# First pair of chunks: direct casts of eight gate-up slots, five stored down sums instead of seven, and another order of the down weights

### What does this kernel compute?

```python
# x: [32, 2048, 1024] float32; hidden 3072; 16 heads of 64; weights of the FFN are int32 in -127..127
xn = _layernorm(x, axis=-1)
# _L0_attn_ref: q, k, v = xn @ w.T per head; scores = (q k^T) * D, D = gamma_h ** (i - j) for i >= j, else 0
#               y = scores v; y = group norm over (time, head dim) of each head, * gn_w + gn_b; y @ wo.T
# _L0_ffn_ref:
gate = jnp.einsum('bsd,hd->bsh', x, wg)      # wg = w_gate / 127, x is xn here
up = jnp.einsum('bsd,hd->bsh', x, wu)
h = jax.nn.silu(gate) * up
return jnp.einsum('bsh,dh->bsd', h, wd)
# x + _L0_attn_ref(xn, ...) + _L0_ffn_ref(xn, w_gate, w_up, w_down)
```

### Which lines change?

- Gate-up weights of pair 0: slots 0 to 3 are still cast to `s_gu` in DRAM and loaded from there. Slots 4 to 11 (`DIRECT`) are cast from `wgu` straight into their ring slot by GpSimd's queue, slot j + 4 being issued in step j, after slot j is released.
- Down weights of pair 0: the second chunk takes the blocks in the order 4 to 7, 0 to 3 (`D_ORDER`), and blocks 4 to 7 stay in the ring from the first chunk, so four loads are gone. The layout of a block in DRAM and in the slot is changed (`_quads`, `d_block`).
- Down sums: five per block are stored instead of seven, in rows of 5 x 2 KB. The two that were negated copies are read from `s_d` in the later pairs instead; the signs of the sums and of the additions in `down_add` are turned for it. ScalarE's `negate` is gone. A ring slot of the later pairs (`n`) is now gathered from four blocks, in rows of 2 KB. There are three buffers for the sums instead of two.
- The asides of TensorE (small statistics products) move from the second to the sixth product of a step, and the wait for the previous step's h22 ahead of them is now taken only in the steps of `ASIDES` (2, 7, 11 of even pairs, 9 of odd ones), not in every step.

```diff
-COMBINED = ((0, 2, 4), (1, 3, 5, 6, 7))
-N_AT = {q: n for n, q in enumerate((0, 2, 4, 1, 3, 5, 6, 7))}
-N_BUF = (0, 0, 0, 1, 0, 1, 0, 1)
+D_ORDER = ((0, 1, 2, 3, 4, 5, 6, 7), (4, 5, 6, 7, 0, 1, 2, 3))
+COMBINED = ((0, 2, 4, 6), (5, 7, 1, 3))
+N_AT = {q: n for n, q in enumerate(COMBINED[0] + COMBINED[1])}
+N_BUF = (0, 1, 0, 1, 2, 0, 1, 2)
+N_COL = {1: 0, 2: 1, 4: 2, 5: 3, 6: 4}
+DIRECT = (4, 5, 6, 7, 8, 9, 10, 11)
+STAGED = tuple(w for w in range(12) if w not in DIRECT)
+ASIDES = ((2, 7, 11), (9,))
...
             if P == 0:
                 out += [("gu", 0, w) for w in range(NW)]
-                out += [("d", ch, q) for ch in range(2) for q in range(8)]
+                out += [("d", 0, q) for q in range(8)] + [("d", 1, q) for q in range(4)]
...
+            if key[0] == "gu" and key[2] in DIRECT:
+                landed[key] = (staged_gu[key[2]], 16)
...
+        for q in range(4, 8):
+            slot_of[("d", 1, q)], landed[("d", 1, q)] = slot_of[("d", 0, q)], landed[("d", 0, q)]
...
-        def n_buf(n):
-            return sums[:, 0:7168] if N_BUF[n] == 0 else ht(8, 14)
+        def n_parts(n):
+            if N_BUF[n] == 1:
+                return (xn[:, 4096:8192], sums[:, 5120:6144])
+            return (sums[:, 0:5120],) if N_BUF[n] == 0 else (ht(8, 10),)
...
+            elif kind == "d":
+                if a == 0 and b < 4:
+                    e.wait_ge(d_pe, b + 1)
+                else:
+                    at_ = D_ORDER[1].index(b)
+                    e.wait_ge(d_pe, 15 + (at_ + 1 if at_ < 7 else 15))
+                if a == 1 or b >= 4 or b in COMBINED[0]:
+                    e.wait_ge(nv_ev, 5 * (N_AT[b] + 1))
...
-                    src = dram["s_n"][2 * EXEC[b // 2] + b % 2]
+                    k, h = EXEC[b // 2], b % 2
+                    if k in N_COL:
+                        src = dram["s_n"][4 * h:4 * h + 4, :, 1024 * N_COL[k]:1024 * N_COL[k] + 1024]
+                    else:
+                        o = 3072 if k == 0 else 0
+                        src = dram["s_d"][4 * h:4 * h + 4, :, o:o + 1024]
+                    src = src.rearrange("q p n -> p q n")
+                    dst = dst.rearrange("p (q n) -> p q n", q=4)
...
+            def direct(w):
+                i = loads.index(("gu", 0, w))
+                wait_released(e, loads[i - R])
+                e.dma_start(out=ring[i % R][:].rearrange("p (a n) -> p a n", a=4),
+                            in_=dram["wgu"][w].rearrange("p (a n) -> p a n", a=4)).then_inc(staged_gu[w], 16)
...
-                        while 14 * staged < 16 * (u - 1):
+                        while 14 * staged < (len(STAGED) + 8) * (u - 1):
...
                         between(P, j)
+                        if P == 0 and j + 4 in DIRECT:
+                            direct(j + 4)
...
-            def negate(ch, q):
...
-                dst = dram["s_n"].rearrange("(k h) p (t n) -> p k h t n", h=2, t=4)[:, :, half, pos, :]
-                e.dma_start(out=dst, in_=n_buf(n).rearrange("p (k n) -> p k n", k=7)).then_inc(n_st[N_BUF[n]], 16)
+                o = 0
+                for t in n_parts(n):
+                    w = t.shape[-1]
+                    e.dma_start(out=dram["s_n"][q][:, o:o + w], in_=t).then_inc(n_st[N_BUF[n]], 16)
+                    o += w
...
                         combine(0, 4)
+                        combine(0, 6)
                         for i in range(8):
                             plain_add(0, i)
-                        for q in (1, 3, 5, 6):
-                            combine(1, q)
+                        combine(1, 5)
+                        combine(1, 7)
+                        e.wait_ge(gs_st[2], 128)
                         x_sums_late(1)
-                        combine(1, 7)
-                        e.wait_ge(n_st[0], 80)
+                        combine(1, 1)
                         x_sums_early(1)
+                        combine(1, 3)
                         for i in range(8):
                             plain_add(1, i)
...
-                            elif tile == 1 and w > 0:
+                            elif tile == 5 and w in ASIDES[0]:
                                 e.wait_ge(h_ev, 4 * w)
                                 l_done += aside(P, w)
...
-                            elif i == 1 and j > 0:
+                            elif i == 5 and j in ASIDES[P % 2]:
                                 e.wait_ge(h_ev, h_at(P, j - 1, 3))
                                 l_done += aside(P, j)
...
-    a = wT.reshape(k // 512, 4, 128, n).transpose(0, 2, 1, 3)
+    a = wT.reshape(k // 512, 2, 2, 128, 2, n // 2).transpose(0, 3, 2, 4, 1, 5)
```

More of the change, by code:

```diff
@@ L185, in build_nc @@
     dram["out"] = nc.dram_tensor("out", [BSEQ * NC4, 4, 128, C], F32, kind="ExternalOutput").ap()
-    for nm, n in (("s_a", 6), ("s_gu", NW), ("s_d", 8), ("s_n", 14)):
+    for nm, n in (("s_a", 6), ("s_gu", len(STAGED)), ("s_d", 8)):
         dram[nm] = nc.dram_tensor(nm, [n, 128, 4096], BF16, kind="Internal").ap()
+    dram["s_n"] = nc.dram_tensor("s_n", [8, 128, 5120], BF16, kind="Internal").ap()
     dram["s_gs"] = nc.dram_tensor("s_gs", [2 * NW, 128, 512 * NB], BF16, kind="Internal").ap()
@@ L255, in build_nc @@
         staged_d = [sem(f"staged_d{i}") for i in range(8)]
-        n_st = [sem(f"n_st{i}") for i in range(2)]
+        n_st = [sem(f"n_st{i}") for i in range(3)]
         gs_st = [sem(f"gs_st{i}") for i in range(3)]
@@ L262, in build_nc @@
         done_of = {"g": g_pe, "u": u_pe}
-        v_ev, t_ev, y_ev, g_ev, cast_a, na_ev, a_ev, b_ev, ca_ev = (
-            sem(n) for n in ("v_ev", "t_ev", "y_ev", "g_ev", "cast_a", "na_ev", "a_ev", "b_ev", "ca_ev"))
+        v_ev, t_ev, y_ev, g_ev, cast_a, a_ev, b_ev, ca_ev = (
+            sem(n) for n in ("v_ev", "t_ev", "y_ev", "g_ev", "cast_a", "a_ev", "b_ev", "ca_ev"))
         q_ev, k_ev, s_ev, st_ev, bn_ev, h_ev, d_ev, ln_v, gn_v, z_ev, x_ev, f_ev, m_ev, cv_ev, xcv = (
@@ L327, in d_block @@
             slot = ring[slot_of[("d", ch, q)]]
-            return slot[:].rearrange("p (j a c n) -> p j a c n", j=2, a=2, c=2)[:, :, a, c, :]
-        def n_buf(n):
-            return sums[:, 0:7168] if N_BUF[n] == 0 else ht(8, 14)
+            return slot[:, 1024 * (2 * a + c):1024 * (2 * a + c + 1)]
+        def n_parts(n):
+            if N_BUF[n] == 1:
+                return (xn[:, 4096:8192], sums[:, 5120:6144])
+            return (sums[:, 0:5120],) if N_BUF[n] == 0 else (ht(8, 10),)
         def n_out(n, k):
-            return n_buf(n)[:, 1024 * k:1024 * (k + 1)].rearrange("p (j n) -> p j n", j=2)
+            i = N_COL[k]
+            t = n_parts(n)
+            return t[1] if N_BUF[n] == 1 and i == 4 else t[0][:, 1024 * i:1024 * (i + 1)]
         def wait_n_out(e, n):
@@ L340, in wait_n_out @@
             if before > 0:
-                e.wait_ge(n_st[b], 16 * before)
+                e.wait_ge(n_st[b], (32 if b == 1 else 16) * before)
             elif b == 0:
@@ L344, in wait_n_out, with wait_released @@
                 e.wait_ge(gs_st[1], 128)
+            elif b == 1:
+                e.wait_ge(gs_st[1], 128)
+                e.wait_ge(u_pe, 48)
             else:
                 e.wait_ge(d_pe, 15)
+        def wait_released(e, key):
+            kind, a, b = key
+            if kind in ("v", "q", "k"):
+                if kind == "v":
+                    e.wait_ge(v_pe, 2 * (16 * a + 12 + 2 * b + 2))
+                elif kind == "q":
+                    e.wait_ge(q_pe, 32 * a + 24 + 4 * b + 4)
+                else:
+                    e.wait_ge(k_pe, 32 * a + 24 + 4 * b + 4)
+                if a == 0:
+                    e.wait_ge(a_st, 96)
+            elif kind == "gu":
+                e.wait_ge(u_pe, 4 * b + 4)
+                e.wait_ge(cv_ev, 10 * b + 10)
+                e.wait_ge(ca_ev, 4 * b + 4)
+            elif kind == "d":
[6 more added lines that the diff above has]
+                    e.wait_ge(nv_ev, 5 * (N_AT[b] + 1))
+            elif kind == "gs":
+                e.wait_ge(g_pe if b % 2 == 0 else u_pe, g_at(a, b // 2, 7))
+            else:
+                e.wait_ge(d_pe, d_pe0(a) + 5 * (b // 2) + (1 if b % 2 == 0 else 5))
         def w_block(w, t, a, b):
@@ L475, in raw @@
                 e.dma_start(out=piece(j), in_=dram["wa"][j]).then_inc(raw_in[j], 16)
[L477 to L500, removed]
             def ring_load(i):
@@ L504, in ring_load @@
                 kind, a, b = key
+                if kind == "gu" and b in DIRECT:
+                    return
                 if i >= R:
-                    wait_released(loads[i - R])
+                    wait_released(e, loads[i - R])
                 dst = ring[i % R][:]
@@ L509, in ring_load @@
                     e.wait_ge(staged_gu[b], 16)
-                    src = dram["s_gu"][b]
+                    src = dram["s_gu"][STAGED.index(b)]
                 elif kind == "d":
@@ L521, in ring_load @@
                     if a == 1 and b == 0:
-                        e.wait_ge(n_st[0], 80)
```

(71 more changed lines are left out.)

11 lines of the change are left out of this document (2 added, 9 removed).

### What did one profiled run look like?

One profiled execution on the slowest core, in us unless ns is written; L12 is line 12 of the kernel. 1 busy time (PEld: TensorE's weight loads), 2 busy tenths in 40 slices (PEclk: granted clock), 3 DMA queues, 4 the chain that ended last, 5 costly groups with the idle time before them and its releaser, 6 DMA issues.

```text
span 3038.0 us, 51652 instructions; the slowest of 8 cores (2997.0 to 3038.0 us)
## 1 busy us (share of the span) xinstructions
PE 2883.1 (95%) x16840; PEld 1452.2 (48%) x16840; DVE 1937.6 (64%) x3500; ACT 706.1 (23%) x1175; POOL 972.7 (32%) x1019
## 2 busy tenths in 40 slices
PE   6899898779999999999999999999999999999999
PEld 3565343334456654444446664444445665444444
DVE  5776563157747677767656767775764767665664
ACT  2122231023102233203302223302310223311320
POOL 4442203023303434334311444433331343431320
PEclk9889999889999999999999999999999999999999
DMA  8886977984770024665573014576477002465455
GB/s 265 175 153 123 220 250 208 261 241 160 246 255 29 3 84 174 229 210 194 197 255 122 29 38 143 183 249 209 155 247 240 2 19 93 146 207 195 146 187 191
DMA packets 147841, 511.23 MB, mean 168 GB/s; under 512 B 41728, under 2 KB 48256, under 8 KB 126848
## 3 DMA queue, kind: packets, MB, share of 16 engines
q1 hardware_dynamic: 86624, 417.62, 41.6%
q0 software_dynamic: 50208, 53.61, 8.2%
q10 hardware_dynamic: 10752, 36.70, 3.8%
HBM read 452.19 MB, written 97.52 MB: 181 GB/s over the span
## 4 chain that ended last, share of the span: by engine, by line
PE 81%; DVE 7%; DMA 7%; issue 3%; POOL 1%; DVEq 0%; ACT 0%; SPq 0%; ACTq 0%; POOLq 0%
PE pb L1652 29%; PE pb L1852 22%; PE pb L1547 14%; PE pb L1538 7%; DMA s_n<-sb_sums 5%; PE pb L1742 3%; DMA s_gs<-sb_sums 2%; PE pb L1593 1%; PE pb L1609 1%; DVE sb_sc L1313 1%; DVE sb_ha L1333 1%; PE pb L1556 1%; PE pb L1566 1%; PE pb L1582 1%; DVE sb_st L1006 1%
## 5 line engine op out<-in xcount | busy, mean ns | idle before, releaser
L1652 PE MATMUL pb<-sb_xn,sb_ring 128*128 128x512 bf16 x2688 | 609.0, 379 | 0.0
L1652 PE MATMUL pb<-sb_sums,sb_ring 128*128 128x512 bf16 x2016 | 464.9, 380 | 54.0 <-DVE sb_ha L1333 32.5
L1652 PEld LDWEIGHTS pb<-sb_xn,sb_ring 128*128 128x128 bf16 x2688 | 262.7, 98 | 317.2 <-issue 1.4
L761 POOL TENSOR_TENSOR sb_sc<-sb_sc 128x512 f32<-128x512 f32 x168 | 213.4, 1271 | 441.1 <-DVE sb_sc L1297 440.8
L1652 PEld LDWEIGHTS pb<-sb_sums,sb_ring 128*128 128x128 bf16 x2016 | 191.7, 98 | 305.8 <-issue 87.3
L1852 PE MATMUL pb<-sb_ring,sb_ha 128*128 128x512 bf16 x1344 | 311.8, 379 | 0.2
L705 POOL TENSOR_TENSOR sb_ha<-sb_ha 128x384 bf16<-128x384 f32 x128 | 127.9, 999 | 552.5 <-DVE sb_ha L1095 552.4
L1852 PE MATMUL pb<-sb_ring,sb_sums 128*128 128x512 bf16 x1344 | 293.5, 379 | 0.0
L1095 DVE SCALAR_TENSOR_TENSOR sb_ha<-sb_ha,sb_g,pb 128x128 f32<-128x128 f32 x512 | 176.8, 345 | 173.5 <-PE pb L1566 132.0
L1206 DVE SCALAR_TENSOR_TENSOR sb_xt<-pb,sb_xt 128x512 f32<-128x512 f32 x212 | 139.8, 687 | 188.8 <-PE pb L1852 184.9
L1297 DVE TENSOR_TENSOR sb_sc<-pb,sb_sc 128x512 f32<-128x512 f32 x168 | 116.1, 691 | 212.3 <-PE pb L1652 211.1
(11 more groups left out here) (135 smaller groups left out, 3933.5 us busy)
## 6 DMA issues: line engine op xcount, KB each, us to landing
sb_ring<-s_gs SPq DMA_DIRECT2D x168, 896.0 KB, 6.3
sb_ring<-s_n SPq DMA_DIRECT2D x98, 1024.0 KB, 6.6
sb_xt<-xq SPq DMA_DIRECT2D x76, 512.0 KB, 6.9
sb_xt<-x SPq DMA_DIRECT2D x50, 512.0 KB, 9.9
out<-sb_xt POOLq DMA_DIRECT2D x48, 512.0 KB, 7.1
s_gs<-sb_sums ACTq DMA_DIRECT2D x24, 896.0 KB, 10.0
sb_ring<-s_d SPq DMA_DIRECT2D x16, 1024.0 KB, 15.4
s_gu<-wgu POOLq DMA_DIRECT2D x12, 1024.0 KB, 38.4
```

What stands on the lines that cost most here:

```text
L761: e.tensor_tensor(low[unit], mix[unit], snap[unit][j % 2], ALU.subtract).then_inc(p_ev, 1)
L1652: m = e.matmul(pb[b][:], wt[:, o:o + 128], x[:, 512 * kc:512 * (kc + 1)], start=k < 2 and kc == 0, stop=k > 4 and kc == 3, skip_group_chec ...
```

### What were the times without the change?

| what | value |
|---|---|
| time, median of 3 runs | 3052.37 us (3044.59 to 3207.67) |
| profiled execution, own time | 3039.5 us |
| span of its slowest core (core 5) | 3038.0 us |
| spans of all cores | 2997.0 to 3038.0 us |
| TensorE matmul busy | 2883.1 us (95%) |
| VectorE / ScalarE / GpSimd busy | 1937.6 (64%) / 706.1 (23%) / 972.7 us (32%) |
| chain that ended last | TensorE 81%, VectorE 7%, DMA 7%, issue 3% |
| DMA | 511.23 MB, mean 168 GB/s |
| `s_gu<-wgu` cast, issue to landing, median | 38.4 us |
| `sb_ring<-s_n` load, issue to landing, median | 6.6 us |

### What did the forecast say?

TensorE was taken to bound most of the kernel, the DMA engines the stretch around the first pair of chunks. 3,050 - 28 - 3 - 20 + 3 = about 3,002 us, range 2,965 to 3,042.

### Did it help?

The edit saved 4.4% of the run time.

The changed kernel takes 2928.62 us in the median of 4 runs (2913.81 to 3451.65), the kernel before 3052.08 us on the same chip. The ratio is 0.956, 95% interval 0.9526 to 0.9595: 4.4% faster. In some executions the cores of one die ran at a lower clock and the time was longer: the medians are over all executions, while ratios and stretches are taken only from those without that.

A forecast was written before the change was run, and what follows sets the result against it.

The forecast's parts named there:

- the wait for the previous step's h22: Later pairs: TensorE's wait in every step cost 32.5 us; other waits take part back, so 20 us counted as gain.
- the three terms that make the sum: Counted gains: 28 us at pair 0's down products, 3 us at its gate-up products, 20 us over later pairs.
- one loss that was counted: Later pairs: loading stored down sums in 2 KB packets loses 0 to 5 us, counted as 3 us.
- The down products of pair 0: At 560 to 634 us: smaller stores and four loads less remove some 28 of 46 us of waits.
- the 46 us of waits: TensorE's waits for down weights (24.5 us) and last residual additions (21.5 us), read as ending the idle at 560 to 634 us.
- the 24.5 us of waits for down weights: TensorE's waits for down weights, taken as part of its idle time at 560 to 634 us.
- The mechanism given for it: At 560 to 634 us: full DMA engines, relieved by 128 packets of 10 KB per store and four 1 MB loads less.
- The direct casts: Gate-up stretch at 293 to 371 us: eight write-and-reload trips vanish, but the stretch gains little, 3 us.
- the needed pace of 14 us per MB: Gate-up casts: 12.15 MB in 166 us, just the needed rate of one slot per step of some 14 us.
- The loads in rows of 2 KB: Later pairs: stored down sums come in 2 KB packets; the load has room, 0 to 5 us lost, 3 counted.
- The way to the other side: Pair 0: casts and gate-up stores exceed the DMA engines, eight steps take 18 us, not 14; kernel ends at 3,065 us.

### Why was the prediction wrong in size?

Forecast was 3,002 us, 1.6% faster, in a range of 2,965 to 3,042; measured were 2928.62 us, 4.4% faster by the ratio of 0.956 (0.9526 to 0.9595). The direction and the places were right; the three terms that make the sum were too small, and one loss that was counted did not come. Of the 129.3 us by which core 5 became faster, 58.8 lie behind pair 0, 51.0 in the down products of pair 0 and 19.9 in its gate-up products.

- **The main cause of the measured outcome is the wait for the previous step's h22** (the last quarter of the gated product that VectorE writes), which TensorE took in every step but the first of a pair, right after its first two products. Forecast: 20 us, as other waits would take part of it back. That is the step that failed most. The stretch from the first product of pair 1 to the end fell from 2403.5 to 2344.7 us, 58.8 us. With nothing but the place of the asides (small statistics products) and this wait changed in the kernel before, it fell to 2346 to 2347 us and the kernel was 2.1% faster (ratio 0.979, 0.975 to 0.983), about half of the whole gain; with the old wait and the old place of the asides put back into the changed kernel it was 2400 to 2402 us again. Nothing took it back: the later pairs have no wait of any size left in which it could hide. And the term was mis-sized already as a cost: one row of the waits, 32.5 us, was read. Two more rows name the same releaser (8.6 and 2.8 us, ahead of asides), and in a step where the row shows 0.29 us of idle time the step became 0.45 us shorter, from 12.54 to 12.09 us. The three rows hold 77 waits and 43.9 us; with those 0.16 us more for each, an estimate, they make 56.2 us.
- It is the place that mattered. With the wait in every step, but after the sixth product, the kernel took 2910.43 us against 3029.97 before (ratio 0.959), and the stretch 2344 to 2346 us.
- **The down products of pair 0.** Forecast: 28 us of the 46 us of waits go. Measured: 51.0 us, from 163.2 to 112.2 us, and 512 products at the 0.219 us (7.0 us for 32) of an undisturbed run make just that 112 us. The step that failed is the share: 18 us of the 46 were taken to stay, and none did. The other 5 us were in no row of waits: without the 46 us the stretch before still took 117.2 us, as TensorE ran slower after its pauses. In the kernel before 64 products took 13.97 us at 561 us and 16.52 us right after a wait of 14.27 us:

```profile
561.33 13.97 PE L1822 MATMUL pb<-sb_ring,sb_ha 128*128 128x512 bf16 x64 [0.34 <-DMA sb_ring<-s_d]
589.57 16.52 PE L1822 MATMUL pb<-sb_ring,sb_yt 128*128 128x512 bf16 x64 [14.27 <-DMA sb_ring<-s_d]
```

Its granted clock right behind that pause was 0.50, the lower of its two levels (1.2 of 2.4 GHz); it was 0.87 on the mean of the next 7 us and 1.00 from 600 us on:

```profile
589.50:593.00 3.50, 3.43 (x9) 1.22 (x10) 0.00 (x0) 0.00 (x0) 0.00 (x0) 0.50 0.97 247
```

- One reading behind that term was loose, without effect on the sum: the 24.5 us of waits for down weights are those of 277 to 640 us, and only 14.6 of them lie at 560 to 634 us, where TensorE idled for 35.6 us.
- The mechanism given for it, that full DMA engines bound this stretch and fewer, longer packets and four loads less relieve them, was half of it. With only the stores as large and as split as before the queues took 93% of the DMA engines, and the stretch stayed at 112 to 113 us. So it did with only the four loads put back, and with only the middle buffer of the sums taken away. With all three it was 132 to 138 us. In the kernel before VectorE stood 93.3 us in front of buffers whose stores had not landed, with the residual additions behind it, and the queue that loads the ring waited 57.2 us for those sums. Any one of the three remedies can be missing, all three cannot. They account for 20 to 26 us; the rest of the 51 was not isolated.
- **The direct casts.** Forecast: 3 us, as the casts would just keep the needed pace of 14 us per MB. Measured: 19.9 us in the gate-up products of pair 0. Two things make it. With the old wait and the old place of the asides put back they took 183.5 us in place of 174. Of these 10 us, 7.4 are idle time at the three asides of pair 0, which stood too early for VectorE's statistics behind the weight sums; this effect was not in the sum at all. With all casts going to DRAM first they took 181 to 196 us, so the direct casts are worth 7 to 22 us, part of it perhaps because four casts of down weights then no longer fall into this stretch. The step that failed is the pace: 12.15 MB in 166 us is the pace at which the program issues casts in the first retention (11 casts of 1 MB in these 166 us), with GpSimd's queue at 53.1% of the engines, and shows no limit of the queue. Eight direct casts had 35.4% of the engines over 161 us, 35.4% x 161 / 8.39 = 6.8 us per MB, and landed in 14.1 us with three steps of some 14 us to spare.
- **The loads in rows of 2 KB.** Forecast: 3 us lost. None are seen: without the wait the stretch from pair 1 to the end is 2346 to 2347 us with 8 KB rows and 2344 to 2346 us with 2 KB rows, and the loads of `s_n` land in 6.7 us where they took 6.6.
- The way to the other side, casts and stores together exceeding the DMA engines at 18 us a step, did not come: the DMA share at 293 to 371 us fell from 1.01 to 0.84, and TensorE was busy for 77.5 to 77.9 of these 78 us on every core.

### What carries over to other kernels?

A wait that TensorE takes in every step, for something that is ready shortly after, cost more here than its row of idle time. Check where it stands before asking whether it is needed: moved four products later it was free (58 us over 77 waits). Look for all rows that name the same releaser, not for the largest alone. Where a stretch is full of DMA and of waits that name each other, count the stretch against the same work undisturbed (512 products in 112 us), not the rows of waits. A pace read from a trace is a limit only if the queue was full; what the program issued is not what the queue can do. Remedies for one stall need not add up: each of three could be missing here at no cost to the stretch, and all three missing cost it 20 to 26 us.

### What did the runs show of the hardware?

The granted clock of the first retention is 1.00 on some cores and 0.81 to 0.82 on others, with the same instructions, and 20 us hang on it. In the changed kernel with the wait taken in every step, but after the sixth product, cores 2 to 7 came to the gate-up products at 257 to 259 us and cores 0 and 1 at 279 us; in the changed kernel's profiled execution all eight did at 278 to 280 us; in the kernel before the late ones were cores 4 and 5, with the middle buffer of the down sums taken away 6 and 7, and with the old place of the asides put back none. Windows from 97 to 256 us of the kernel with the late wait, first of core 0, then of core 2:

```profile
97.00:256.00 159.00, 159.00 (x1207) 95.88 (x1203) 111.26 (x234) 33.61 (x60) 61.11 (x83) 0.81 0.66 144
...
97.00:256.00 159.00, 151.45 (x1375) 98.67 (x1397) 124.66 (x264) 39.06 (x71) 65.37 (x89) 1.00 0.75 155
```

Of the two levels 1.2 and 2.4 GHz the second core holds the upper one; 0.81 is neither, and it is the same at 100 to 110, 110 to 180 and 180 to 250 us, with TensorE busy throughout. Ahead of that both cores paused alike (busy for 3.1 and 3.4 us of 80 to 90 us). The Trainium skill, page "TensorE: Matmul & The Clock Gate", section "Seeing it yourself", describes a current limiter that takes the whole die to 81.2% of the clock once a third core of it runs dense matmuls. The size agrees with the 0.81 here. The reach doesn't, and the measurement decides: cores 0 and 1 had it while cores 2 and 3 of the same die stayed at 1.00, and from 634 to 2900 us, where all eight cores are busy almost without a gap, the clock is 1.00. What decides which cores get it is open. It is no part of the change's gain: the changed kernel had the slower clock on all cores in its profiled execution, the kernel before on two, and core 5, which is compared here, had it in both. In the kernel with the late wait the two cores that had it took 2909 to 2910 us of span, the six others 2887 to 2890.

A cast by DMA cost the engines the same in either form: 53.1% x 16 x 166 / 12.15 = 116 us of one engine per MB to DRAM in packets of 0.5 KB, and 35.4% x 16 x 161 / 8.39 = 109 us into the ring in packets of 7.3 KB on average. What the direct form saves is the trip behind it, not the cast.
